# Attention steps of a latent-attention kernel: scores three steps ahead, key transposes four, rotated keys stored twice by GpSimd

## The diff under test

Scores run three steps ahead of the values (`AHEAD`), key transposes four. `scores` is cut into `mask_and_rope` and `latent`, and the transposes of probabilities go between the two; the values of a step come ahead of them. GpSimd's last addition writes the rotated keys twice side by side, so that one transpose gives both halves of the partitions and one ScalarE copy takes them, where there were two. Rotary keys are transposed and copied ahead of the latent ones, with semaphores of their own. VectorE's softmax runs two steps ahead of the loop's step instead of one, and the next block's first `compress` goes behind the last values.

```diff
@@ -667,7 +668,7 @@
     ktn = [sb(f"key_latT{i}", [P, GROUPS * GR]) for i in range(2)]
     ktr = [sb(f"key_ropeT{i}", [P, GROUPS * GR]) for i in range(2)]
     q_rope = sb("q_rope", [P, TB, HH])
-    rot = [sb(f"rot{i}", [GR, GROUPS, R]) for i in range(2)]
+    rot = [sb(f"rot{i}", [GR, GROUPS, 2, R]) for i in range(2)]
     rc = sb("rot_c", [GR, GROUPS, R])
     rs = sb("rot_s", [GR, GROUPS, R])
 
@@ -705,6 +706,7 @@
         sem(s) for s in ("qc_hi_ok", "qc_lo_ok", "q_mm", "q_act", "q_dve"))
     idx_ok, rot_cs, rot_ok = (sem(s) for s in ("idx_ok", "rot_cos_sin", "rot_ok"))
     gath = [sem(f"gathered{i}") for i in range(SLOTS)]
+    tr_mm, tr_ev = sem("tr_mm"), sem("tr_ev")
     t_mm, t_ev, s_mm, s_red, s_scl, s_max, s_sub, s_exp, s_sum, s_inv, s_pn, pf_ok = (
         sem(s) for s in ("t_mm", "t_ev", "s_mm", "s_red", "s_scl", "s_max", "s_sub", "s_exp",
                          "s_sum", "s_inv", "s_pn", "pf_ok"))
@@ -808,7 +810,7 @@
             kr = kvg[:, s, :, KVC:ROW]
             pool.wait_ge(gath[s], gathered(b))
             if s >= 2:
-                pool.wait_ge(t_mm, c8(b, s - 1))
+                pool.wait_ge(tr_mm, c8(b, s - 1))
             if s >= 1 or not first:
                 pool.wait_ge(rot_ok, c8(b, s))
             pool.tensor_tensor(rc[:, :, :].rearrange("p g (h r) -> p g h r", h=2),
@@ -820,7 +822,8 @@
                                   w["sinq"][:, bass.ds(ph, GROUPS), 32 * hf:32 * hf + 32],
                                   ALU.mult).then_inc(rot_cs, 1)
             pool.wait_ge(rot_cs, c24(b, 3 * s + 3))
-            pool.tensor_tensor(rot[s % 2][:, :, :], rc[:, :, :], rs[:, :, :], ALU.add).then_inc(rot_ok, 1)
+            pool.tensor_tensor(rot[s % 2][:, :, :, :], rc[:, :, :].unsqueeze(2).to_broadcast([GR, GROUPS, 2, R]),
+                              rs[:, :, :].unsqueeze(2).to_broadcast([GR, GROUPS, 2, R]), ALU.add).then_inc(rot_ok, 1)
 
         def body(b, first, last):
             if first:
@@ -875,26 +878,27 @@
             pe.wait_ge(rot_ok, c8(b, s + 1))
             if s >= 2:
                 pe.wait_ge(t_ev, c8(b, 1 if s == 2 else s))
+                pe.wait_ge(tr_ev, c8(b, 1 if s == 2 else s))
             for g in range(GROUPS):
-                pe.transpose(ps[:, key_bank(s), g * GR:(g + 1) * GR], kvg[:, s, g, 0:KVC], ident[:, :])
+                last = pe.transpose(ps[:, key_bank(s) + 1, g * GR:(g + 1) * GR],
+                                    rot[s % 2][:, g, :, :].rearrange("p c r -> p (c r)"), ident[:, :])
+            last.then_inc(tr_mm, 1)
             for g in range(GROUPS):
-                last = pe.transpose(ps[0:R, key_bank(s) + 1, g * GR:(g + 1) * GR], rot[s % 2][:, g, :], ident[:, :])
+                last = pe.transpose(ps[:, key_bank(s), g * GR:(g + 1) * GR], kvg[:, s, g, 0:KVC], ident[:, :])
             last.then_inc(t_mm, 1)
 
-        def scores(b, s):
-
-            pe.wait_ge(t_ev, c8(b, s + 1))
-
-            def out(e, g, side):
-                return ps[side * HALF:side * HALF + SR, e, g * GK:(g + 1) * GK]
-
-            def queries(g, side):
-                q0 = s * STEP + GSTART[g] + side * GQ
-                return slice(q0, q0 + GQ)
-
-            def keys(g, side):
-                return slice(g * GR + side * HALF, g * GR + side * HALF + GK)
-
+        def out(e, g, side):
+            return ps[side * HALF:side * HALF + SR, e, g * GK:(g + 1) * GK]
+
+        def queries(s, g, side):
+            q0 = s * STEP + GSTART[g] + side * GQ
+            return slice(q0, q0 + GQ)
+
+        def keys(g, side):
+            return slice(g * GR + side * HALF, g * GR + side * HALF + GK)
+
+        def mask_and_rope(b, s):
+            pe.wait_ge(tr_ev, c8(b, s + 1))
             for e in range(2):
                 if s >= 1:
                     pe.wait_ge(s_red, c16(b, 2 * s - 1 + e))
@@ -904,12 +908,16 @@
                 for side in range(2):
                     for e in range(2):
                         pe.matmul(out(e, g, side),
-                                  q_rope[sides[e], queries(g, side), :].rearrange("p q i -> p (q i)"),
+                                  q_rope[sides[e], queries(s, g, side), :].rearrange("p q i -> p (q i)"),
                                   ktr[s % 2][sides[e], keys(g, side)], start=False, stop=False, skip_group_check=True)
+
+        def latent(b, s):
+            pe.wait_ge(t_ev, c8(b, s + 1))
             for e in range(2):
                 for g in range(GROUPS):
                     for side in range(2):
-                        last = pe.matmul(out(e, g, side), q_lat[:, e, queries(g, side), :].rearrange("p q i -> p (q i)"),
+                        last = pe.matmul(out(e, g, side),
+                                         q_lat[:, e, queries(s, g, side), :].rearrange("p q i -> p (q i)"),
                                          ktn[s % 2][:, keys(g, side)], start=False, stop=(g == GROUPS - 1),
                                          skip_group_check=True)
                 last.then_inc(s_mm, 1)
@@ -958,29 +966,33 @@
             turn_keys(b, 1)
             pe.wait_ge(q_act, c12(b, 12))
             pe.wait_ge(q_dve, c12(b, 12))
-            scores(b, 0)
-            turn_keys(b, 2)
-            scores(b, 1)
+            for s in range(AHEAD):
+                mask_and_rope(b, s)
+                latent(b, s)
+                if s + 2 <= AHEAD:
+                    turn_keys(b, s + 2)
+            turn_probs(b, 0)
             for s in range(STEPS):
+                if s:
+                    values(b, s)
+                if s + AHEAD < STEPS:
+                    mask_and_rope(b, s + AHEAD)
+                if s + 1 < STEPS:
+                    turn_probs(b, s + 1)
+                if s + AHEAD < STEPS:
+                    latent(b, s + AHEAD)
                 if s == 0:
-                    scores(b, 2)
-                turn_probs(b, s)
-                if s >= 1 and s + 2 < STEPS:
-                    scores(b, s + 2)
-                if s + 3 < STEPS:
-                    turn_keys(b, s + 3)
-                if s == STEPS - 3:
-                    pe.wait_ge(t_ev, c8(b, STEPS))
+                    values(b, s)
+                if s + AHEAD + 1 < STEPS:
+                    turn_keys(b, s + AHEAD + 1)
                 for t in tiles_at(s):
                     if last_block:
                         ln_f.turn(pe, 0, t, (2, 3))
                     else:
                         ln.turn(pe, b + 1, t, (2, 3))
-                if s == STEPS - 1 and not last_block:
-                    pe.wait_ge(s_red, c16(b, 16))
-                    compress(pe, b + 1, 0, w, rowsT, ps, ln, qc_mm)
-                values(b, s)
             if not last_block:
+                pe.wait_ge(s_red, c16(b, 16))
+                compress(pe, b + 1, 0, w, rowsT, ps, ln, qc_mm)
                 compress(pe, b + 1, 1, w, rowsT, ps, ln, qc_mm)
 
             for h in range(H):
@@ -1006,13 +1018,15 @@
                 act.wait_ge(qc_mm, c2(b, m + 1))
                 act.activation(dst[:, :], ps[:, m, 0:TB], ACT.Copy).then_inc(qc_hi_ok, 1)
 
-        def take_keys(b, s):
-            act.wait_ge(t_mm, c8(b, s + 1))
+        def take_rope_keys(b, s):
+            act.wait_ge(tr_mm, c8(b, s + 1))
             if s >= 2:
                 act.wait_ge(s_mm, c16(b, 2 * s - 2))
-            act.activation(ktn[s % 2][:, :], ps[:, key_bank(s), 0:GROUPS * GR], ACT.Copy)
-            act.activation(ktr[s % 2][0:R, :], ps[0:R, key_bank(s) + 1, 0:GROUPS * GR], ACT.Copy)
-            act.activation(ktr[s % 2][R:P, :], ps[0:R, key_bank(s) + 1, 0:GROUPS * GR], ACT.Copy).then_inc(t_ev, 1)
+            act.activation(ktr[s % 2][:, :], ps[:, key_bank(s) + 1, 0:GROUPS * GR], ACT.Copy).then_inc(tr_ev, 1)
+
+        def take_latent_keys(b, s):
+            act.wait_ge(t_mm, c8(b, s + 1))
+            act.activation(ktn[s % 2][:, :], ps[:, key_bank(s), 0:GROUPS * GR], ACT.Copy).then_inc(t_ev, 1)
 
         def exps(b, s):
             act.wait_ge(s_sub, c8(b, s + 1))
@@ -1044,24 +1058,35 @@
                 split_compressed(b)
             for o in range(0, len(q_out), 2):
                 if o == 22:
-                    take_keys(b, 0)
+                    take_rope_keys(b, 0)
+                    take_latent_keys(b, 0)
                 act.wait_ge(q_mm, c24(b, o + 1))
                 act.activation(q_dst(o), ps[:, q_bank(o), 0:TB], ACT.Copy).then_inc(q_act, 1)
-            take_keys(b, 1)
-            exps(b, 0)
-            take_keys(b, 2)
+            take_rope_keys(b, 1)
+            take_latent_keys(b, 1)
+            for s in range(2, AHEAD + 1):
+                take_rope_keys(b, s)
+                exps(b, s - 2)
+                take_latent_keys(b, s)
+            take_probs(b, 0)
             for s in range(STEPS):
+                if s and s + AHEAD < STEPS:
+                    take_rope_keys(b, s + AHEAD)
+                if s + AHEAD - 1 < STEPS:
+                    exps(b, s + AHEAD - 1)
+                if s and s + AHEAD < STEPS:
```

(24 more changed lines are left out.)

## The program it belongs to

```python
x = x + xattn(layernorm(x), ctx, itok)      # x 16x100x512, ctx 16x361x512, itok 16x100
x = x + ffn(layernorm(x))                   # silu(x Wg) * (x Wu), then Wd; inner width 1408
# xattn: 16 heads, latent keys of 128, rotary part of 64
kv_c = kv @ W_kvc ; q_c = q @ W_dq
scores = (q_nope . k_nope + rope(q_rope) . rope(k_rope)) / sqrt(192)
good = (k_ids <= qs) & (k_ids >= qs - 8)    # qs: the token's own position in ctx: 9 keys per query
attn = softmax(where(good, scores, -1e30))
out = (attn @ v) @ W_o
```

## The kernel as it stood

| | |
|---|---|
| median of 3 runs | 809.82 us (803.5 to 812.01) |
| profiled execution | 814.96 us, span 813.2 us |
| TensorE busy | 752.5 us (93%) |
| VectorE, ScalarE, GpSimd busy | 453.0, 422.4, 286.1 us |
| mean granted clock of TensorE | 0.959 |
| attention steps of block 0 (124 to 172 us) | 48.0 us, granted clock 0.86, GpSimd busy 39.19 us |
| steps of block 1 (219 to 268.2 us) | 49.2 us, granted clock 0.93, GpSimd busy 28.21 us |
| steps of block 3 (411.5 to 459 us) | 47.5 us, granted clock 0.86, GpSimd busy 28.22 us |

### Its profile

The page is one execution under the profiler, slowest core; times in us unless marked ns, Lnnn a source line. Parts: engine busy times, 40 slices in busy tenths (PEclk is TensorE's granted clock), DMA queues, the critical chain, the costliest instruction groups (busy, mean ns, idle before and its releaser), DMA issues.

```text
span 813.2 us, 18729 instructions
## 1 busy us (share of the span) xinstructions
PE 752.5 (93%) x7102; PEld 699.5 (86%) x7102; DVE 453.0 (56%) x986; ACT 422.4 (52%) x939; POOL 286.1 (35%) x447
## 2 busy tenths in 40 slices
PE   4898988999988999999999999879999999999997
PEld 3787877779977998779987799769999999999997
DVE  3978765644665447544466346664684263626342
ACT  4787734764466535654357545665587232323231
POOL 2555558787057822488035841411000000000000
PEclk9999998999998999889989899989999999999999
DMA  8799732141103202031010302029010212121021
GB/s 288 254 319 301 238 108 59 37 109 37 57 12 86 62 7 66 2 106 44 27 42 25 108 20 66 2 53 407 19 49 1 66 34 65 32 57 40 17 66 33
DMA packets 33274, 69.53 MB, mean 86 GB/s; under 512 B 5617, under 2 KB 16913, under 8 KB 33201
## 3 DMA queue, kind: packets, MB, share of 16 engines
q1 hardware_dynamic: 24144, 41.79, 17.4%
q0 software_dynamic: 9056, 26.68, 9.9%
HBM read 57.19 MB, written 11.27 MB: 84 GB/s over the span
## 4 chain that ended last, share of the span: by engine, by line
PE 70%; ACT 6%; DVE 4%; POOL 3%; issue 3%; DVEq 0%; ACTq 0%; POOLq 0%
PE ps L1276 17%; PE ps L991 12%; PE ps L870 10%; PE ps L1308 9%; PE ps L996 6%; PE ps L161 3%; PE ps L912 3%; PE ps L938 2%; PE ps L906 2%; POOL gathered L796 2%; PE ps L879 2%; ACT key_ropeT L1015 2%; ACT key_latT L1013 1%; PE ps L881 1%; ACT key_ropeT L1014 1%
## 5 line engine op out<-in xcount | busy, mean ns | idle before, releaser
L796 POOL DMA_INDIRECT gathered<-kv_table,idx x120 | 130.3, 1086 | 31.0 <-issue 29.8
L1132 DVE TENSOR_TENSOR o_lo<-q_lat,o_hi 128x320 fp32r<-128x320 f32 x80 | 64.5, 810 | 102.2 <-ACT o_hi L1040 99.7
L991 PE MATMUL ps<-o_hi,wvo_hi 128*128 128x320 f32 x320 | 97.0, 314 | 1.8 <-ACT o_hi L1040 1.8
L1040 ACT ACTIVATE o_hi<-q_lat 128x320 fp32r<-128x320 f32 x80 | 65.3, 822 | 61.5 <-PE ps L991 61.4
L991 PE MATMUL ps<-o_hi,wvo_lo 128*128 128x320 f32 x320 | 95.8, 311 | 0.0
L1360 ACT ACTIVATE silu<-ps,ffn_scale 128x320 f32<-128x320 f32 x55 | 29.0, 528 | 97.4 <-PE ps L1276 97.4
L814 POOL TENSOR_TENSOR rot_c<-gathered,cosq 128x192 f32<-128x192 f32 x40 | 24.6, 616 | 150.9 <-PE ps L881 148.9
L549 POOL TENSOR_TENSOR lnf_rstd<-lnf_var,lnf_power 80x4 f32<-80x4 f32 x5 | 5.1, 1017 | 195.6 <-DVE lnf_var L543 195.6
L1411 DVE SCALAR_TENSOR_TENSOR hidden<-ps,ffn_scale,silu 128x320 f32<-128x320 f32 x55 | 30.2, 549 | 60.5 <-ACT silu L1360 52.8
L991 PEld LDWEIGHTS ps<-o_hi,wvo_hi 128*128 128x128 f32 x320 | 60.7, 190 | 2.4 <-ACT o_hi L1040 2.1
L991 PEld LDWEIGHTS ps<-o_hi,wvo_lo 128*128 128x128 f32 x320 | 60.7, 190 | 0.3
(11 more groups left out here) (173 smaller groups left out, 1952.6 us busy)
## 6 DMA issues: line engine op xcount, KB each, us to landing
ctx_raw<-ctxT_dram SPq DMA_DIRECT2D x16, 722.0 KB, 7.6
head_w<-head_w_dram SPq DMA_DIRECT2D x16, 576.0 KB, 5.4
ffn_raw<-ffn_w_dram POOLq DMA_DIRECT2D x11, 768.0 KB, 12.2
kv_table<-tab POOLq DMA_DIRECT2D x16, 288.0 KB, 6.5
rows<-x_dram SPq DMA_DIRECT2D x5, 640.0 KB, 5.1
residual<-x_dram SPq DMA_DIRECT2D x20, 160.0 KB, 2.4
x_rows<-residual SPq DMA_DIRECT2D x20, 160.0 KB, 2.0
rows<-x_rows SPq DMA_DIRECT2D x5, 640.0 KB, 4.8
```

The costliest lines, as they stand in the source:

```text
L796: pool.indirect_dma_start(out=kvg[:, s, g, :], out_offset=None, in_=table, in_offset=bass.IndirectOffsetOnAxis(ap=idx[:, k:k + 1], axis=0) ...
L991: last = pe.matmul(ps[:, 4 + m, 0:TB], w[wt][:, h, cols], o_hi[h % 2][:, :], start=(h == 0 and n == 0), stop=False, skip_group_check=True)
L1040: act.activation(o_hi[h % 2][:, :], q_lat[:, h % 2, :, h // 2], ACT.Copy).then_inc(oh_ok, 1)
L1132: dve.tensor_tensor(o_lo[h % 2][:, :], q_lat[:, h % 2, :, h // 2], o_hi[h % 2][:, :].bitcast(F32), ALU.subtract).then_inc(ol_ok, 1)
```

## Expected

The prediction took TensorE as the pace, with small waits. Gains of 1.2 us in middle and 2.5 us in first steps made 3.7 us for each of four blocks, 15 us, block 0 even: 796 us, between 780 and 811.

## Measured

Change in run time: +0.66%.

The changed kernel took 813.83 us (median of 33 runs, 808.85 to 819.42), the kernel before 809.56 us (33 runs, 803.13 to 814.72): ratio 1.0066, 95% interval 1.0049 to 1.0083. It is slower by 0.7%, where 796 us was forecast. A ratio leaves out runs over 1.5% above the fastest of their kernel. The profiled execution took 814.01 us.

A forecast was written before the change was run, and what follows sets the result against it.

The forecast's parts named there:

- block 0: GpSimd, nearly full with the gathers, takes 0.45 us longer in each of eight steps: 3.6 us, eating that block's gain.
- middle steps: Second rotary copy and its wait go, wider transposes come: 0.25 us for each of about five steps, 1.2 us a block.
- last steps: End of each block: nothing counted, as a wait of some 2 us stays and the low clock with it.
- first steps: Start of each block: ready transposes cut TensorE's 1.57 us wait below 1 us and the clock holds; 2.5 us in all.
- The strongest way to no gain: Softmax chain still stops TensorE in first steps, clock falls, last steps wait 1.5 us a block longer uncovered: about 812 us.

The follow-up runs named there:

- second trace: The kernel before, unchanged, traced a second time: 811.24 us at a mean granted clock of 0.971.
- first trace of before: The kernel before, unchanged, in the profiled execution that the prediction rests on: 814.96 us.

## Review

### Why the prediction was wrong

**The main cause.** GpSimd sets the pace of block 0, where it issues the gathers as well, and the change made its work longer there: its last addition of a step writes the rotated keys twice. Block 0, from its first query to its output projection, took 63.5 and 64.5 us in two traces before, and 68.3 and 69.2 us after. With the addition written once in block 0 alone (and there the two copies and narrow transposes that go with it), and all else as changed, it took 66.3 us, and the kernel the time of the kernel before (ratio 0.9997, interval 0.9967 to 1.0026; the change as it is: 1.0066). With the addition doubled in block 0 alone the kernel took 813.96 us, beside 813.69 for the change itself on the same chip. The group of GpSimd's last additions from 112 to 172 us (count, busy us, mean ns, idle us before), changed and with the addition written once in block 0:

```profile
L825 POOL TENSOR_TENSOR rot<-rot_c,rot_s 128x384 f32<-128x384 f32 x8 | 8.0, 998 | 0.6
```

```profile
L826 POOL TENSOR_TENSOR rot<-rot_c,rot_s 128x192 f32<-128x192 f32 x8 | 4.7, 592 | 0.6
```

Eight additions make 3.3 us. From the first gather's issue to the end of the last rotation GpSimd took 49.6 us against 46.3, and 45.7 and 46.2 before. The scores followed it: the eighth ended 54.3 and 54.4 us after the block's first query in two traces of the change, though in one of them the queries took 1.5 us longer at a lower clock; they ended after 52.4 us with the addition written once in block 0, and 52.3 and 52.9 before. By the output projection block 0 had lost 2.0 to 2.9 us to the doubling in the traces. The times put it at 5.6 us (0.9997 against 1.0066, with some 2.8 us of uncertainty either way); which part of the difference to the traces is clock and which is chance stays open.

**The step that failed.** The forecast was 796 us: it took 3.7 us off each of blocks 1 to 4, 1.2 in the middle steps, 2.5 in the first and nothing in the last, and let block 0 come out even. The terms of the first and of the last steps failed. In blocks 1 to 3 the middle steps (from the third to the eighth scores) gained 9.4 us in sum, of which 3.0 is clock that the forecast looked for in the first steps. The first steps (up to the third scores) lost 2.2 instead of gaining 7.5, and where nothing was counted the last steps (from the eighth scores to the output projection, the tail of a block) lost 4.7 and the queries 2.0. All that follows block 0's output projection up to the end of attention gained 2.3 us, not 15, and block 0 lost 4.8.

**Block 0: mechanism right, the rest of it missed.** The forecast had this cost at 3.6 us and let the block's other gains cancel it. No such gain showed: even with the addition written once block 0 took 1.8 to 2.8 us more than before. The new order brings GpSimd's pace in earlier. TensorE's timeline in block 0, changed:

```profile
144.76 0.55 PE L883 MATMUL ps<-ident,rot 128*128 128x128 f32 x3 [2.38 <-POOL rot L825]
...
146.85 1.52 PE L919 MATMUL ps<-key_latT,q_lat 128*56 128x63 f32 x24
```

and before (second trace):

```profile
139.75 0.88 PE L912 MATMUL ps<-key_latT,q_lat 128*56 128x63 f32 x24
...
142.07 0.55 PE L879 MATMUL ps<-ident,gathered 128*128 128x128 f32 x3 [0.97 <-POOL rot L823]
```

With key transposes four steps ahead, the fourth rotation is waited for ahead of the third scores; before, it came behind them. The third scores ended 34.9 and 35.3 us after the block's first query instead of 31.0 and 28.2. That alone isn't lost for good: with the addition written once they ended after 33.0 and 33.6 us, and the eighth scores after 52.1 and 52.4, no later than before. What the new order loses for good lies behind the eighth scores, in the tail of the block: 14.1 and 14.8 us in the changed traces and 14.3 and 14.0 with the addition written once, against 12.2 and 10.6 before and 12.2 in the old order with the doubling alone. So this part goes with the order and not with the doubling. In these tails TensorE stood idle for 1.9 to 2.7 us at clocks of 0.76 and 0.77, before for 1.5 at 0.86 and 1.00. Which part of the new order makes the wait longer stays open.

**The middle steps: right, and too small.** The forecast was 1.2 us a block for one ScalarE copy of the rotary keys in place of two. At full clock the middle steps took 18.7 to 18.8 us in every block from 1 to 4, against 20.9 in block 1 before. With the addition written once, and so with two copies, it took 20.2 to 20.3 us in blocks 1 to 3: some 1.5 us go with the doubled keys and their one copy, and some 0.6 with the order. The clock fell there in the old order (0.85 in block 2, 0.92 in block 3) and held in the new one (1.00), which made another 2.2 and 0.8 us. Over blocks 1 to 3 this stretch went from 65.7 to 56.3 us.

**The first steps: wrong.** The forecast counted 2.5 us a block: transposes that are ready fill TensorE's wait of 1.57 us for VectorE's reduction, and the clock holds. With the addition written once the wait did fall to 0.61 us, yet the third scores ended 8.1 us after the queries, as before. What filled the wait were six transposes of keys that the old order makes behind the third scores: TensorE was busy for 7.1 us of this stretch instead of 6.3. With the doubled addition the wait fell to 1.06 us only, and the third scores ended after 8.9 us: beside the doubled addition VectorE's softmax runs slower, and TensorE waits for it. The clock that was to come back had been read from one window, 0.84 from 316 to 331 us in block 2 before. Cut at the end of the third scores, the same trace shows that it held in the first steps and fell behind them (the third number from the end of a line is the clock):

```profile
318.20:326.30 8.10, 6.28 (x165) 4.93 (x164) 5.46 (x17) 3.79 (x9) 4.55 (x10) 0.99 0.02 6
326.30:331.00 4.70, 4.70 (x48) 3.91 (x52) 1.96 (x8) 3.00 (x7) 1.87 (x4) 0.50 0.01 3
```

So in blocks 2 and 3 this term is part of the gain in the middle, which took 23.1 us there at a clock of 0.85. There was less of it in the others: in block 1 the clock held in both stretches (1.00), in block 4 it was 0.87 and 0.97.

**The last steps: not counted, and they cost.** The forecast left them even. Over blocks 1 to 3 the tail went from 39.8 to 44.5 us (41.3 in the first trace of before). TensorE stood 2.1 to 2.9 us idle in a tail where it had been 1.6, and the clock was 0.67, 0.76 and 0.77 where it had been 0.75, 0.75 and 0.86. With the addition written once these tails took 42.2 us, so about half of the loss goes with the doubling and the rest with the order. Putting the next block's first matmuls (`compress`) back ahead of the last values didn't help (814.46 us, tails 46.3 us). The queries of these blocks went from 60.7 to 62.7 us: between the tail and block 3's queries the clock was back at 1.00, but a wait of 2.02 us stood ahead of them (1.60 before), and they took 21.8 us at a clock of 0.92 instead of 20.3. Queries and steps of blocks 1 to 3 came to 190.3 us against 190.7.

**The sum.** Span times granted clock is an estimate of the time with no clock loss; it treats waits as if they too grew with a lower clock. It was 781.6 us over 35 listed runs of the change and 783.5 to 784.0 over three sets of runs of the kernel before: some 2 us saved. The rest of the span, which the estimate puts down to the clock, went from 21 to 25 us up to 31 us, at mean clocks of 0.971 (52 runs) and 0.962. The strongest way to no gain that the forecast named, 812 us, came close to the measurement, in part by luck. The tails did grow by the 1.5 us a block that it gave, but not for want of the compress, and the clock didn't fall in the first steps as it said; block 0's loss isn't in it.

### What to carry to other kernels

Look for the one stage where an engine that is idle elsewhere is the pace: GpSimd was busy 35% of the kernel and paced block 0, and 0.4 us more in each of its eight steps there took back in the traces (2.0 to 2.9 us) about what the other four blocks gave (2.3). Work that fills a wait gains nothing in that stretch; look for the gain where the work was taken from, and count it there. A step that gets shorter in the middle of a stage is worth only what the start and the end of that stage, with their waits and clock, leave of it; add up the whole stage. And before a loss of clock is counted as a gain to come, cut the window until the loss has a place, and look at whether the one profiled run is a usual one: here it was slower than all 33 timed ones.

### What the runs showed of the hardware

In these traces a VectorE instruction of two inputs that started while GpSimd added lasted until the addition had ended. In the changed kernel the multiplication of probabilities took 0.98 us, from 329.51 to 330.49, beside an addition of GpSimd from 329.42 to 330.41; the same one took 0.22 us at 336.23, when GpSimd was idle. The reduction to the maximum, of one input, kept 0.21 us at 332.01, while GpSimd multiplied until 332.22. The Trainium skill says so ("SBUF — State Buffer", "SBUF: two separate sides"): VectorE and GpSimd share a pair of ports as an exclusive lock that is held for a whole instruction. By that rule a longer GpSimd instruction holds VectorE longer, and the trace agrees: in the first steps of block 2 this multiplication took 0.98 us beside the addition of 0.99, and 0.46 us at the same place before, where a GpSimd multiplication of 0.39 us ran beside it.

The same kernel takes a different clock from run to run: 18 runs of the kernel before on one chip had mean granted clocks of 0.962 to 0.981 at 802.86 to 814.19 us, a spread larger than the effect of the change.
